# One score of each self-attention step behind the product with the values, and the quotient one step earlier on VectorE

## What was changed

On TensorE a step's scores used to stand two behind each pair of `shifted` products, and a fifth one, in steps with c = 0, behind `product`. Now the first pair is followed by two, the second by one, and whatever is left (one, or two where c = 0) comes behind `product`. On VectorE `normalise` moves one step earlier, behind the third read of the step with c = 1, and `finish` moves directly ahead of it. `combine` stays at the end of the step with c = 2. Nothing is computed in another way, and no instruction is added or left out.

```diff
-        normalised = {TT * h + TT + 2: h for h in range(NH)}
+        normalised = {TT * h + TT + 1: h for h in range(NH)}
+        combined = {2 * TT * g + 2 * TT + 2: g for g in range(NH // 2)}
         squared = {2 * TT * g + 2 * TT + 3: g for g in range(NH // 2)}
         rms_of = {2 * TT * g + 3 * TT: g for g in range(NH // 2)}
         finished = {2 * TT * g + 3 * TT + 1: g for g in range(NH // 2)}
...
                     for pair in range(2):
                         if st < STEPS:
                             shifted(st, pair)
-                        for key in uses[st][2 * pair:2 * pair + 2]:
+                        for key in uses[st][2 * pair:2 + pair]:
                             run(key)
...
                         if key[0] == "sums":
                             sums(key[1])
                         else:
                             product(*key[1:])
-                    for key in uses[st][4:]:
+                    for key in uses[st][3:]:
                         run(key)
...
                 for st in range(STEPS + TAIL):
-                    for key in uses[st][:2]:
+                    for key in uses[st][:3]:
                         read(key)
+                    if st in finished:
+                        finish(finished[st])
                     if st in normalised:
                         normalise(normalised[st])
-                    for key in uses[st][2:]:
+                    for key in uses[st][3:]:
                         read(key)
-                    if st in normalised and normalised[st] % 2:
-                        combine(normalised[st] // 2)
-                    if st in finished:
-                        finish(finished[st])
+                    if st in combined:
+                        combine(combined[st])
```

## What the kernel has to compute

```python
q, k = rope(x @ Wq.T), rope(x @ Wk.T)        # 16 heads, each with two halves of width 16
v = (x @ Wv.T)                               # 16 heads of width 32
p1 = softmax(q1 @ k1.T * scale); o1 = p1 @ v
p2 = softmax(q2 @ k2.T * scale); o2 = p2 @ v
attn = o1 - lam * o2                         # lam from the four lambda vectors
attn = attn * rsqrt(mean(attn * attn) + EPS) * gamma * (1 - LAMBDA_INIT)
x = layernorm(x + attn @ Wo.T)
```

## Where the time went without the edit

| what | value |
|---|---|
| median of three runs | 1445.43 us (1444.2 to 1445.55) |
| profiled execution, its own time | 1449.38 us |
| its span in the trace | 1447.6 us |
| TensorE matmul busy | 1332.7 us (92%), 6891 instructions |
| VectorE busy | 945.5 us (65%) |
| ScalarE busy | 781.7 us (54%) |
| GpSimd busy | 785.0 us (54%) |
| window 450 to 500 us (inside self-attention) | TensorE 43.53 us, VectorE 38.87, ScalarE 33.60, GpSimd 35.12, of 50 |

### One profiled run, no edit

How to read it: one execution, slowest core, us unless ns; L and a number is a source line. 1 busy time by engine, 2 the same in 40 slices (tenths; PEclk the granted TensorE clock), 3 DMA queues, 4 the chain that set the end, 5 groups by cost and what they waited for, 6 DMA issues and landing times.

```text
span 1447.6 us, 20010 instructions
## 1 busy us (share of the span) xinstructions
PE 1332.7 (92%) x6891; PEld 773.7 (53%) x6891; DVE 945.5 (65%) x1541; ACT 781.7 (54%) x1019; POOL 785.0 (54%) x421
## 2 busy tenths in 40 slices
PE   8989988888888888899999798999999999999996
PEld 6877433333333333336787563444443578888885
DVE  7666677877777778743635577888885285444343
ACT  4231366666766666655775664677766433232331
POOL 5333367677677566663674356566667967501011
PEclk9999799999999999999999898999999999999999
DMA  7473212322322232114464487679864356010100
GB/s 280 177 244 131 81 48 68 88 77 78 84 73 72 63 104 68 38 44 162 168 225 140 158 267 194 166 214 262 234 197 148 124 172 259 1 59 1 58 30 29
DMA packets 95277, 184.09 MB, mean 127 GB/s; under 512 B 15300, under 2 KB 17732, under 8 KB 94664
## 3 DMA queue, kind: packets, MB, share of 16 engines
q1 hardware_dynamic: 95176, 182.77, 40.6%
HBM read 113.24 MB, written 68.42 MB: 125 GB/s over the span
## 4 chain that ended last, share of the span: by engine, by line
issue 34%; PE 33%; POOL 15%; DVE 11%; ACT 5%; DMA 2%; SPq 0%; POOLq 0%; DVEq 0%; ACTq 0%
PE self_ps_t L91 6%; PE self_ps_o L1831 6%; PE self_ps_s L1783 5%; DVE self_neg_max L2253 5%; POOL cross_partial L848 5%; PE self_ps_s L91 3%; POOL self_partial L2125 3%; PE self_ps_t L1806 2%; PE self_ps_t L1816 2%; ACT self_probs L1998 2%; PE self_ps_t L1820 2%; PE self_ps_o L91 1%; POOL cross_out L855 1%; POOL f_down_lo L907 1%; POOL f_up_lo L902 1%
## 5 line engine op out<-in xcount | busy, mean ns | idle before, releaser
L2253 DVE TENSOR_REDUCE self_neg_max<-self_ps_s 128x1 f32<-128x512 f32 x512 | 322.7, 682 | 117.9 <-PE self_ps_s L1783 117.9
L1998 ACT ACTIVATE self_probs<-self_ps_t 128x1024 f32<-128x1024 f32 x256 | 248.5, 1021 | 113.6 <-PE self_ps_t L1806 110.0
L2125 POOL TENSOR_TENSOR self_partial<-self_probs 128x1024 f32<-128x1024 f32 x64 | 156.8, 2470 | 159.4 <-ACT self_probs L1998 159.4
L1783 PE MATMUL self_ps_s<-self_k_stack,self_q_stack 48*128 48x512 f32 x512 | 176.6, 446 | 38.2 <-DVE self_neg_max L2253 31.7
L937 DVE TENSOR_REDUCE cross_minima<-self_ps_s 128x32 f32<-128x512 f32 x256 | 162.6, 681 | 28.4 <-PE self_ps_s L522 23.3
L1831 PE MATMUL self_ps_o<-self_probs,self_v 128*32 128x512 f32 x1024 | 141.1, 623 | 22.9 <-DVE self_first L2269 11.9
L2125 POOL TENSOR_TENSOR self_partial<-self_partial,self_probs 128x1024 f32<-128x1024 f32 x64 | 156.9, 2471 | 5.5 <-ACT self_probs L1998 4.5
L707 ACT ACTIVATE cross_probs<-self_ps_t 128x1024 f32<-128x1024 f32 x128 | 125.7, 1021 | 54.0 <-PE self_ps_t L545 52.0
L1783 PEld LDWEIGHTS self_ps_s<-self_k_stack,self_q_stack 48*128 48x128 f32 x512 | 77.5, 193 | 125.0 <-DVE self_neg_max L2253 114.4
L91 PE MATMUL self_ps_t<-f_y_hi,f_up_hi 128*128 128x512 f32 x352 | 137.4, 390 | 1.3 <-DVE f_y_lo L1003 0.8
L91 PE MATMUL self_ps_t<-f_y_lo,f_up_hi 128*128 128x512 f32 x352 | 137.0, 389 | 0.0
(11 more groups left out here) (300 smaller groups left out, 2715.3 us busy)
## 6 DMA issues: line engine op xcount, KB each, us to landing
self_q_stack<-scratch_q SPq DMA_DIRECT2D x192, 64.0 KB, 2.2
self_k_stack<-scratch_k SPq DMA_DIRECT2D x192, 64.0 KB, 2.2
cross_q_stack<-scratch_cq SPq DMA_DIRECT2D x48, 256.0 KB, 5.2
cross_k_stack<-scratch_ck SPq DMA_DIRECT2D x48, 256.0 KB, 7.0
scratch_q<-parts SPq DMA_DIRECT2D x8, 1024.0 KB, 4.0
scratch_k<-parts SPq DMA_DIRECT2D x8, 1024.0 KB, 4.0
scratch_ck<-m_parts SPq DMA_DIRECT2D x16, 512.0 KB, 3.9
scratch_cq<-m_parts SPq DMA_DIRECT2D x16, 512.0 KB, 3.6
```

The lines of the kernel that those rows point to most:

```text
L1783: pe.matmul(bank[:, :], q_stack[rows, h % SLOTS, pair, n * P:(n + 1) * P], k_stack[rows, h % SLOTS, pair, :], start=True, stop=True).then_ ...
L1998: act.activation(probs[:, st % PB, 2 * pair:2 * pair + 2, :], slot[:, :, :], ACT.Exp, scale=SCALE).then_inc(turn_read, 1)
L2125: pool.tensor_tensor(total, former if c == 1 else total, probs[:, st % PB, heads, :], ALU.add).then_inc(added, 1)
L2253: dve.tensor_reduce(neg_max[:, h % 2, col:col + 1], bank[:, :], AX_X, ALU.max, negate=True).then_inc(scores_read, 1)
```

## On the chip

New time over old: 1.0256, so slower.

The changed kernel takes 1486.85 us (median; 1485.11 to 1488.06) against 1445.49 us before: the ratio is 1.0256, 95% interval 1.0212 to 1.0300. It is slower by about 41 us, where 37 us of gain were forecast. Single executions of a kernel can fall into a slower state of the chip, and the ratios leave such executions out.

The account below looks back on a forecast made before the run. TensorE was taken to set the pace in self-attention, with two waits for VectorE (31.7 and 22.9 us) on the chain. Gains of 27 + 22.9 less 13, about 37 us, gave 1408 us, between 1394 and 1426.

Parts of the forecast that it names:

- TensorE's product with the values waits 22.9 us for VectorE's quotient, which empties its bank, and that wait goes.: Self-attention: the quotient, moved up, ends at about 432.8, before TensorE wants the bank, so the 22.9 us go.
- With the fourth score behind the product a plain step falls from 2.93 to 2.72 us.: Self-attention's plain step, 2.93 us: the read ends under the product; TensorE's own work is 2.72 us.
- That gives 27 us back in 128 steps.: TensorE's wait ahead of the scores: about 0.2 us back per step, some 27 us, at most 31.7 us.
- The score behind the quotient's next read waits 0.4 us in each group, 13 us.: Held score is read behind the quotient; the score three places later waits some 0.4 us in 32 groups, 13 us.
- The sum is a gain of 37 us.: Whole kernel: 27 + 22.9 - 13, about 37 us gained, giving 1408 us; chance of faster 0.93.
- Slower only if VectorE falls behind at the quotient, 1455 us.: VectorE, held at the quotient until the inverse: two more reads per group, 32 groups lose about 10 us; slower 0.04.

## Review

### Why the prediction was wrong

The main cause: in every pair of groups VectorE forms the difference of the two halves (o1 less lam times o2), an instruction that the change leaves as it is. The new order let it start 0.18 us behind the start of GpSimd's last addition of the group, where it had started 0.28 us ahead of it (one pair of each trace). It then took 2.73 us in the median in place of 0.87 us. VectorE read no row maxima of the scores meanwhile, all three score banks stayed full, TensorE paused for 1.75 to 1.78 us, and its granted clock fell from 2.4 to 1.2 GHz for 4 to 11 us, in 13 of 16 pairs of groups. With the addition told to wait for the difference, and nothing else altered, the changed kernel took 1424.05 us in place of 1486.85 us; with the addition cut to an eighth of its columns it took 1417.34 us.

The size fits roughly. 13 pauses of 1.75 to 1.78 us are 23 us. Over the whole profiled execution the time at half clock was 167 us in the changed kernel and 73 us with the shortened addition; half of the 93 us between them, 47 us, is lost work. Together that is 70 us, and these two executions lie 62.5 us apart (1483.2 and 1420.7 us). The estimate is some 7 us too high, but by it about two thirds of the damage was the clock, and only a third the pause.

Point by point:

- *TensorE's product with the values waits 22.9 us for VectorE's quotient, which empties its bank, and that wait goes.* Right: it is 0.0 us in the page of the changed kernel. The quotient starts 0.02 us behind ScalarE's inverse.
- *With the fourth score behind the product a plain step falls from 2.93 to 2.72 us.* Right for a step undisturbed: with the addition made to wait, steps begin at 414.81 and 417.52 us, 2.71 us apart.
- *That gives 27 us back in 128 steps.* Borne out as far as the traces show: with the addition made to wait, the next step falls from 2.94 to 2.70 us and the one with the sums from 5.01 to 4.89 us. The page's wait of the scores does not show it (33.5 us in that kernel, 31.7 us before), because the wait of the next point is in it.
- *The score behind the quotient's next read waits 0.4 us in each group, 13 us.* Mis-sized: it waits 0.70 to 0.73 us, some 23 us for 32 groups. VectorE does the quotient and then the held score's read after the inverse, and TensorE has only some 0.6 us of its own work to cover that.
- *The sum is a gain of 37 us.* With 23 us in place of 13 it is 27 us, and that is what the steps gained once the collision was taken out: from the first quotient to the last it is 479.1 us before and 450.8 us with the addition made to wait, 28 us less. Ahead of the first quotient another 5.9 us were gained, where the clock was half for some 21 us before and 7 us here. Behind the last quotient 8.8 us were lost, for which the forecast had no term: the difference now stands a step behind its quotient, two other instructions of VectorE (0.72 and 0.22 us) come between the last two of them, TensorE pauses 1.33 us in place of 0.68, and some 20 us at half clock follow, in which the same 48 products take 15.21 us in place of 8.22. That leaves 25.4 us between the two profiled executions, and 21 us between the medians (1445.25 and 1424.05 us), just inside the range forecast (1394 to 1426 us). What the end costs was read from the traces; no run put it right.
- *Slower only if VectorE falls behind at the quotient, 1455 us.* This step failed, and with it the sign. The forecast asked only in which order VectorE does its own instructions, and took the length of each from the kernel before; the difference went from 0.87 to 2.73 us. It did not ask what GpSimd does at the new time of the instructions that read two operands from SBUF. The rows to ask it of were there: in the kernel before, the addition behind the difference took 2.82 us where its neighbour took 2.37 us. Nor had the forecast a term for the clock, which fell with each of the 13 long differences.

That what costs is the meeting of the difference and the addition, and not VectorE's hold at the quotient, TensorE's new order or the amount of GpSimd's work, is shown by the two runs above: both leave VectorE's and TensorE's lists as changed, and the first of them leaves GpSimd all its work. That each fall of the clock is due to the pause is read from the traces: 13 long differences, a fall 3 to 5 us behind the start of each, one further fall in the steps (at 633 us, behind pauses of 0.64 and 0.47 us), and none from 176 to 636 us where the addition was shortened. No run held the clock up through such a pause, so the price of the pause at full clock was not measured by itself.

The Trainium skill, page "SBUF — State Buffer", section "Who interferes with whom", states that a VectorE instruction with two SBUF inputs and a GpSimd instruction that reads SBUF exclude each other for a whole instruction, and that the one issued first goes first. The trace agrees: the difference that came 0.18 us late ended 0.55 us behind the addition, and the addition that came 0.28 us late grew by 0.45 us, to 2.82 us. The reads of the maxima, with their operand in PSUM, kept their 0.68 us in both kernels.

The two halves of the change cannot be had singly: with the order of the scores alone the kernel took 1566.13 us, with VectorE's list alone 1530.24 us, against 1446.73 us before. With the scores alone the product waits up to 2.7 us for a quotient that stands behind a late read and the finishing product, and the clock is 0.79 from 200 to 640 us; that was read from its trace and not tested further. Where the difference was moved three reads later the kernel took 1448.73 us, no gain: the collision was gone, but ScalarE's square and the product behind it came late, with a pause of 1.00 us and falls of the clock of about 4 us.

### What to carry to other kernels

Before a list on VectorE is shifted, find its instructions with two SBUF operands and lay their new start beside GpSimd's instructions: here half a microsecond decided whether one took 0.87 or 2.75 us, and a semaphore that settles who goes first turned a loss of 41 us into a gain of 21 us. When TensorE sets the pace at full clock, price a new pause at its length and at what the clock takes behind it, and look at the granted clock in windows of a microsecond, since busy shares stay high (92% in both kernels) while it runs at half speed.

### What the runs showed of the hardware

A pause of 1.75 to 1.78 us in a TensorE that was otherwise busy was followed by half clock in each of 13 cases. Summed as missing shares of the clock that is 3.4 to 10.2 us a time, so up to 5.1 us of lost work behind 1.78 us of waiting. The fall is not immediate: TensorE stood idle in 436 to 437 us and the granted clock fell at 439 us, when it was busy again. The Trainium skill, page "TensorE: Matmul & The Clock Gate", section "HAM oscillation — how this bites in real kernels", describes a loop in which a wait in each round brings the clock down each time. The trace agrees in that, with one fall for each long difference; but the waits of that loop last some 3 to 5 us, and here falls followed pauses of 1.78 us and less. With pauses of 0.63 and 1.00 us within two microseconds (the difference moved later) the clock fell in about every second pair; with one pause of 0.69 to 0.73 us and one of 0.3 us in each group (the addition made to wait) it stayed at 1.00 from 173 to 572 us. It then fell for 7 us behind pauses of 0.64 and 0.46 us within three microseconds.
